# Spreading the y offsets and the masks over their nodes' partitions by DMA through DRAM instead of by TensorE

## The diff under test

The y rows (`xy[:, 1, :]`) and the masks are no longer spread by TensorE into PSUM. SyncE stores each of the two tiles (96 x 512) to a DRAM scratch, waits until it is there, and loads it back three times, once for each third, with each of 24 rows repeated on 5 partitions. ScalarE (`distances_y`) and VectorE (`hats_y`) read the spread rows from SBUF (`y_over`, `mask_over`) instead of from PSUM. The turns of the two PSUM groups are renumbered (from 8 uses a job to 6 after the first), and `distances_y`, `bend_y` and `hats_y` come later in the order of their engines.

```diff
+        y_over, mask_over = s.sb("y_over", [KROWS, THIRDS, N]), s.sb("mask_over", [KROWS, THIRDS, N])
...
+            def spread_rows(Y, X, name, rows, ready, out, over, landed, free):
+
+                n, u = number(Y, X), X % 2
+                sp.wait_ge(set_up, SET_UP)
+                sp.wait_ge(ready, n + 1)
+                sp.dma_start(scratch[name][u], rows).then_inc(out[u], 16)
+                sp.wait_ge(set_up, SET_UP)
+                sp.wait_ge(out[u], 16 * (pairs(Y, X) + 1))
+                if not (isinstance(n, int) and n == 0):
+                    sp.wait_ge(free, n)
+                for third in range(THIRDS):
+                    src = scratch[name][u][32 * third:32 * third + 24, None, :].to_broadcast([24, NI, N])
+                    sp.dma_start(over[:, third, :], src).then_inc(landed[u], 16)
+
+            def spread_y(Y, X):
+                spread_rows(Y, X, "y_rows", xy[:, 1, :], xy_ready, y_out, y_over, y_in, dist_ready)
+
+            def spread_mask(Y, X):
+                spread_rows(Y, X, "mask_rows", mask[:, :], mask_ready, mask_out, mask_over, mask_in, haty_ready)
...
                     sp.wait_ge(x_mm, NJ * n + 1)
                     load_xa(*after(Y, X))
                     load_table(*after(Y, X))
+                    spread_y(*after(Y, X))
+                    spread_mask(*after(Y, X))
                     made = sp.to_reg(2 + n + 1)
                     sp.wait_ge(set_up, SET_UP)
                     sp.wait_ge(x3_ready, made)
...
                     pe.wait_ge(prod_dve, 4 * n + 3)
-                    pe.wait_ge(dist_ready, n + 1)
                     spread_x(0, Y, X, g(0))
                     pe.wait_ge(prod_dve, 4 * n + 4)
-                    pe.wait_ge(haty_ready, n + 1)
                     offsets(*after(Y, X), g(1))
                     pe.wait_ge(moved_ready, 2 * n + 1)
                     spread_x(1, Y, X, g(2))
+                    features(Y, X)
                     pe.wait_ge(xy_ready, n + 2)
                     pe.wait_ge(om_read, n + 2)
-                    spread_y(g(3))
-                    features(Y, X)
-                    pe.wait_ge(prod_dve, 4 + 4 * n + 1)
-                    spread_x(2, Y, X, g(4))
+                    spread_x(2, Y, X, g(3))
                     pe.wait_ge(table_in[X % 2], 16 * THIRDS * (pairs(Y, X) + 1))
                     contract(0, Y, X)
-                    pe.wait_ge(dist_ready, n + 2)
-                    spread_x(3, Y, X, g(5))
+                    pe.wait_ge(prod_dve, 4 + 4 * n + 1)
+                    spread_x(3, Y, X, g(4))
+                    contract(1, Y, X)
                     pe.wait_ge(prod_dve, 4 + 4 * n + 2)
-                    pe.wait_ge(mask_ready, n + 2)
-                    spread_mask(g(6))
-                    contract(1, Y, X)
+                    spread_x(4, Y, X, g(5))
+                    contract(2, Y, X)
                     pe.wait_ge(moved_ready, 2 * n + 2)
-                    spread_x(4, Y, X, g(7))
-                    contract(2, Y, X)
-                    pe.wait_ge(haty_ready, n + 2)
-                    spread_x(5, Y, X, g(8))
+                    spread_x(5, Y, X, g(6))
...
-                nc.scalar.activation(dist[:, :, :], group[0:KROWS, g], ACT.Abs, bias=mem["node_y"][:, :]).then_inc(dist_ready, 1)
+                nc.scalar.activation(dist[:, :, :], y_over[:, :, :], ACT.Abs, bias=mem["node_y"][:, :]).then_inc(dist_ready, 1)
...
-                    distances_y(*then, g(3))
-                    move(1, Y, X)
                     distances_x(0, *then)
                     distances_x(1, *then)
                     slopes_x(0, *then)
+                    move(1, Y, X)
                     distances_x(2, *then)
                     distances_x(3, *then)
                     slopes_x(1, *then)
+                    distances_y(*then)
                     spans(*then)
...
-            def hats_y(Y, X, g, first=False):
+            def hats_y(Y, X, first=False):
                 n, u = number(Y, X), X % 2
-                dve.wait_ge(m_mm, n + 1)
+                dve.wait_ge(mask_in[u], 16 * THIRDS * (pairs(Y, X) + 1))
...
                     inside(*then)
-                    product(2, Y, X, g(4))
+                    product(2, Y, X, g(3))
+                    hats_x(0, *then)
+                    product(4, Y, X, g(5))
+                    hats_x(1, *then)
+                    product(5, Y, X, g(6))
                     bend_y(*then)
-                    hats_y(*then, g(6))
-                    product(4, Y, X, g(7))
-                    hats_x(0, *then)
-                    product(5, Y, X, g(8))
-                    hats_x(1, *then)
+                    hats_y(*then)
                     cover(*then)
                     finish(Y, X)
```

More of the change, by code:

```diff
@@ L1199, in phase_sampling @@
         x3_out = [s.sem(f"x3_out{u}") for u in range(2)]
-        om_mm, y_mm, m_mm, x_mm, fa_mm, c_mm = (s.sem(n) for n in ("om_mm", "y_mm", "m_mm", "x_mm", "fa_mm", "c_mm"))
+        om_mm, x_mm, fa_mm, c_mm = (s.sem(n) for n in ("om_mm", "x_mm", "fa_mm", "c_mm"))
+        y_out, mask_out, y_in, mask_in = ([s.sem(f"{n}{u}") for u in range(2)] for n in ("y_out", "mask_out", "y_in", "mask_in"))
         xy_ready, om_read, rows_near, cols_near, rows_ready, cols_ready = (
@@ L1256, in _ @@
             load_z(0, 1)
+            spread_y(0, 0)
+            spread_mask(0, 0)
             with sp.Fori(0, JOBS_Y) as Y:
@@ L1276, in _ @@
             sp.wait_ge(xa_in[0], 32 * (JOBS // 2 + 1))
+            sp.wait_ge(y_in[0], 16 * THIRDS * (JOBS // 2 + 1))
+            sp.wait_ge(mask_in[0], 16 * THIRDS * (JOBS // 2 + 1))
             sp.wait_ge(table_in[0], 16 * THIRDS * (JOBS // 2 + 1))
@@ L1295, in spread @@
                 return last
[L1297 to L1301, removed]
             def spread_x(j, Y, X, g):
@@ L1337, in _ @@
             offsets(0, 0, 0)
[L1338 to L1342, removed]
             with pe.Fori(0, JOBS_Y) as Y:
@@ L1380, in move @@
             def move(k, Y, X):
-                n, g = number(Y, X), (1 + X + (0, 5)[k]) % 2
+                n, g = number(Y, X), (1 + X + (0, 4)[k]) % 2
                 act.wait_ge(x_mm, NJ * n + BY_POOL[k] + 1)
@@ L1390, in read_offsets @@
                 if not (isinstance(n, int) and n == 0):
-                    act.wait_ge(y_mm, n)
+                    act.wait_ge(set_up, SET_UP)
+                    act.wait_ge(y_out[(X + 1) % 2], 16 * (pairs(Y, X) + X % 2))
                     act.wait_ge(far_ready, NJ * n)
                     act.wait_ge(span_ready, n)
-                    act.wait_ge(m_mm, n)
+                    act.wait_ge(mask_out[(X + 1) % 2], 16 * (pairs(Y, X) + X % 2))
                 nc.scalar.activation(xy[:, :, :], group[0:ROWS3, g, 0:2, :], ACT.Copy).then_inc(xy_ready, 1)
@@ L1422, in spans, with distances_y @@
                 nc.scalar.activation(span[:, :, :], xy[:, :, :], ACT.Abs).then_inc(span_ready, 1)
-            def distances_y(Y, X, g):
+            def distances_y(Y, X):
                 n = number(Y, X)
-                act.wait_ge(y_mm, n + 1)
+                act.wait_ge(y_in[X % 2], 16 * THIRDS * (pairs(Y, X) + 1))
                 if not (isinstance(n, int) and n == 0):
                     act.wait_ge(bent_ready, n)
-                nc.scalar.activation(dist[:, :, :], group[0:KROWS, g], ACT.Abs, bias=mem["node_y"][:, :]).then_inc(dist_ready, 1)
+                nc.scalar.activation(dist[:, :, :], y_over[:, :, :], ACT.Abs, bias=mem["node_y"][:, :]).then_inc(dist_ready, 1)
                 act.wait_ge(dist_ready, n + 1)
@@ L1455, in _ @@
             bounds(0, 0)
-            distances_y(0, 0, 1)
+            distances_y(0, 0)
             for part in range(3):
@@ L1555, in hats_y @@
                 nc.vector.scalar_tensor_tensor(out=hat_y[:, u].rearrange("p t n -> p (t n)"), in0=bent[:, :, :].rearrange("p t n -> p (t n)"),
-                                               scalar=15 / 16, in1=group[0:KROWS, g].rearrange("p t n -> p (t n)"), op0=ALU.min, op1=ALU.mult
+                                               scalar=15 / 16, in1=mask_over[:, :, :].rearrange("p t n -> p (t n)"), op0=ALU.min, op1=ALU.mult
                                                ).then_inc(haty_ready, 1)
@@ L1588, in _ @@
             bend_y(0, 0)
-            hats_y(0, 0, 0, first=True)
+            hats_y(0, 0, first=True)
             hats_x(0, 0, 0)
@@ L2392, in program @@
                "x3": dram("x3", [B, C, TOK + TH * W]), "table": dram("table", [THIRDS, 24, PAD, PAD, C]),
-               "low_om": dram("low_om", [PAD, PAD, OMC]), "rows": dram("rows", [2, P, P]), "rrow": dram("rrow", [3, 32, P])}
+               "low_om": dram("low_om", [PAD, PAD, OMC]), "rows": dram("rows", [2, P, P]), "rrow": dram("rrow", [3, 32, P]),
+               "y_rows": dram("y_rows", [2, ROWS3, N]), "mask_rows": dram("mask_rows", [2, ROWS3, N])}
     with Scope(nc, "mid") as s:
```

## The program it belongs to

```python
om = jnp.einsum('bchw,oc->bohw', z, om_w) + om_b[None, :, None, None]
offset = om[:, :off_ch].reshape(B_, G, K * K, 2, H_, W_)
mask = jax.nn.sigmoid(om[:, off_ch:]).reshape(B_, G, K * K, H_, W_)
...
val = _bilinear(fg, py, px) * mask[:, :, :, None]
wr = dcn_w.reshape(G, CG, CG, K * K)
out = jnp.einsum('bgtchw,goct->bgohw', val, wr) + dcn_b.reshape(1, G, CG, 1, 1)
feat_align = jax.nn.relu(out.reshape(B_, OUT_NC, H_, W_))
return feat_align + feat_arm
```

## The kernel as it stood

| what | value |
|---|---|
| time, median of 3 | 11734.1 us (11586.83 to 11761.79) |
| time of the profiled execution | 11586.93 us |
| its span | 11584.8 us |
| busy over the span | PE 82%, DVE 61%, ACT 50%, POOL 25% |
| mean granted TensorE clock | 0.855 |
| first and last start of a contraction (L1332) | 3750.1 and 9903.2 us |
| DVE L1537 (cover), mean of one | 1.21 us |
| DVE L1582 (last addition, x3), mean of one | 0.42 us |

### Profiler output for the unedited kernel

How to read it: one execution, slowest core, us unless ns; L and a number is a source line. 1 busy time by engine, 2 the same in 40 slices (tenths; PEclk the granted TensorE clock), 3 DMA queues, 4 the chain that set the end, 5 groups by cost and what they waited for, 6 DMA issues and landing times. The chain is left out here.

```text
span 11584.8 us, 226418 instructions
## 1 busy us (share of the span) xinstructions
PE 9525.0 (82%) x74361; PEld 5804.5 (50%) x74362; DVE 7109.6 (61%) x9766; ACT 5827.9 (50%) x7868; POOL 2905.9 (25%) x1766
## 2 busy tenths in 40 slices
PE   9888879888984999999999759999999999536537
PEld 6777754444441555555555425555555555335426
DVE  0777758888872777777777636666666666341242
ACT  2222222222222777777777737777777777331221
POOL 0000023333321333333333313333333333100000
PEclk8555589999995999999999968888889999668769
DMA  4222235555555222222222252222222222313515
GB/s 118 81 77 77 83 99 149 146 145 147 146 134 137 76 76 76 77 73 78 78 77 73 67 122 72 71 71 71 71 72 75 71 71 72 76 35 95 165 44 162
DMA packets 1467717, 1072.65 MB, mean 93 GB/s; under 512 B 963334, under 2 KB 1159286, under 8 KB 1466250
## 3 DMA queue, kind: packets, MB, share of 16 engines
q1 hardware_dynamic: 1446412, 1026.73, 33.0%
q10 hardware_dynamic: 20480, 33.57, 0.9%
HBM read 765.02 MB, written 227.73 MB: 86 GB/s over the span
## 5 line engine op out<-in xcount | busy, mean ns | idle before, releaser
L1573 DVE SCALAR_TENSOR_TENSOR sa_prod<-sa_group,sa_hat_y 120x1536 f32<-120x1536 f32 x1024 | 1795.8, 1754 | 1600.1 <-PE sa_group L1294 1595.9
L1497 POOL TENSOR_TENSOR sa_moved<-sa_moved,sa_hat_y 120x1536 f32<-120x1536 f32 x512 | 1767.0, 3451 | 2868.3 <-ACT sa_moved L1385 2868.3
L1294 PE MATMUL sa_group<-sa_hat_x,sm_sel 32*120 32x512 f32 x9216 | 1851.8, 677 | 195.0 <-issue 181.7
L1332 PEld LDWEIGHTS sa_result<-sa_prod,sa_table 120*64 120x64 f32 x24576 | 1334.5, 137 | 587.5 <-issue 391.7
L1332 PE MATMUL sa_result<-sa_prod,sa_table 120*64 120x128 f32 x24576 | 1554.7, 276 | 0.0
L1385 ACT ACTIVATE sa_moved<-sa_group 120x1536 f32<-120x1536 f32 x512 | 743.3, 1452 | 713.9 <-PE sa_group L1294 713.9
L1438 ACT ACTIVATE sa_far<-sa_xy,sa_node_x 96x512 f32<-96x512 f32 x1548 | 1022.4, 708 | 0.0
L1287 PE MATMUL sa_group<-sm_z,sm_om_w 97*96 97x512 f32 x1548 | 860.6, 700 | 117.0 <-DMA sm_om_w<-low_om_scratch 77.4
L1562 DVE SCALAR_TENSOR_TENSOR sa_hat_x<-sa_far,sa_slope 96x1024 f32<-96x1024 f32 x772 | 934.6, 1211 | 0.1
L750 ACT ACTIVATE ge_sq<-ge_bank 128x512 f32<-128x512 f32 x384 | 229.1, 597 | 1368.0 <-PE ge_bank L644 1084.2
L282 PE MATMUL pr_ppr<-pr_wc,pr_xs 64*128 64x128 f32 x4096 | 780.9, 434 | 149.5 <-DVE pr_pre L337 144.8
(11 more groups left out here) (330 smaller groups left out, 13243.7 us busy)
## 6 DMA issues: line engine op xcount, KB each, us to landing
sa_table<-table_scratch SPq DMA_DIRECT2D x774, 360.0 KB
pr_xs<-in_x SPq DMA_DIRECT2D x512, 128.0 KB, 2.6
ge_xd<-ge_x1T SPq DMA_DIRECT2D x512, 128.0 KB, 2.4
table_scratch<-su_wide SPq DMA_DIRECT2D x72, 648.0 KB
sm_z<-xr_scratch SPq DMA_DIRECT2D x262, 128.0 KB
sa_xa<-xr_scratch SPq DMA_DIRECT2D x258, 128.0 KB, 3.1
sa_xa<-x_scratch SPq DMA_DIRECT2D x258, 128.0 KB, 3.1
st_xs<-in_x SPq DMA_DIRECT2D x256, 128.0 KB, 2.6
```

The lines of the kernel that those rows point to most:

```text
L1294: last = nc.tensor.matmul(group[0:KROWS, g, third, :], sel[strip, :], src(strip), start=True, stop=True)
L1332: last = nc.tensor.matmul(result[C * half:C * half + C, u, 0, P * (k % 2):P * (k % 2) + P], table[:, u, third, 2 * k + j, :], tokens[:, k] ...
L1497: pool.tensor_tensor(moved[:, k], moved[:, k], hat_y[:, u], ALU.mult).then_inc(prod_pool, 1)
L1573: nc.vector.scalar_tensor_tensor(out=prod[:, k].rearrange("p t n -> p (t n)"), in0=group[0:KROWS, g].rearrange("p t n -> p (t n)"), scalar ...
```

## Forecast, written ahead of the run

TensorE bound sampling before; afterwards a ring over SyncE, DMA and VectorE would, at about 27 to 28 us a job against about 23. 256 jobs x 4.3 us added about 1,100 us: 12,750 us, range 12,250 to 13,350.

## On the chip

Change in run time: +12.9%.

The kernel takes 13190.74 us (median of 4 runs, 13186.35 to 13384.18) against 11729.25 us before (11586.83 to 11761.79): ratio 1.129, 95% interval 1.1163 to 1.1418. By the medians it is slower by about 1,460 us.

A forecast was written before the change was run, and what follows sets the result against it.

The forecast's parts named there:

- a ring: Sampling loop: SyncE's queue, DMA and VectorE close a ring, since the x3 store stands behind spreads x3 needs; 27 to 28 us.
- The sum: All parts of the sampling ring added: about 27 to 28 us a job, against about 23 us now.
- the y store with its landing: SyncE's store of the y rows in sampling: 0.7 us to issue, about 4 to land behind 1,080 KB of table.
- The loads and the x3 store: SyncE's issues of x3, z, xa and table in each sampling job: 8.2 us.
- the y spreads: SyncE's issue of three spread loads of the y rows in each sampling job: 2.7 us.
- the mask store with its wait: SyncE's store of the masks in sampling: 0.7 us to issue, 2.5 to 3 to land.
- its spreads and their landing: Three spread loads of the masks in sampling: 2.7 us to issue, 3 to land.
- from the start of `hats_y` to the x3 store: VectorE's end of the sampling job: hat_y 1.75 us, cover 1.21, last addition 0.42, some 0.3 of signals.
- Bytes are no limit: DMA in sampling: an extra 1.9 MB a job roughly doubles the share from 0.31, still no limit.
- The way to a faster kernel: Transfers overlap in sampling, leaving the ring under TensorE's and ScalarE's work, near 19 us a job; faster by over 2%: 0.06.
- the three landings: Landings of y store, mask store and mask spreads in the sampling ring; a faster kernel needs them under 2 us altogether.
- that side: The faster outcome: sampling saves about 3 us a job, ending near 10,950 us; faster by over 2%: 0.06.

## Looking back

### Why the prediction was right

The main cause of the loss is one dependence in the order of SyncE's queue. The store of x3 stands behind the spread masks of the next job, and x3 itself is finished by VectorE only after it has used those masks. So each job pays in series for issuing the loads, two stores with their landings, six spread loads with theirs, and VectorE's last work: 29.38 us, where TensorE had bound the job at 20.91 us in a job at a granted clock of 1.00, and at about 23 us on average. With the x3 store alone issued one job later, all transfers and all engine work kept, the kernel took 11592.39 us instead of 13190.74: the whole loss was gone (ratio to the kernel before 0.9992, 0.9979 to 1.0005; sampling 7,739 us before this move, 6,132 with it, 6,139 in the kernel before the change).

- **That a ring forms and where it closes: right.** The prediction said that SyncE, DMA and VectorE would form a ring through the x3 store, over `hats_y`, which needs the spread masks. The trace shows it link by link; `hats_y` waited for the masks in 257 of its 258 executions, 294.8 us in all.
- **The sum: too small.** It said 27 to 28 us a job and 4.3 us more than before; measured were 29.38 us and 6.25. Two steps went wrong. The terms listed add to 28.2 to 28.7 and were rounded down to "27 to 28", with 27.3 used for the time. And the y store with its landing was put at 4.7 us behind 1,080 KB of table; it took 6.03, of which the landing was 5.4 at the median. With that store moved ahead of the loads it landed in 2.5 us, so standing behind them cost it 2.9 us. The loss in sampling was therefore 1,600 us instead of 1,100. The predicted 12,750 us fell 440 us short of the measured 13,191, which the stated range of 12,250 to 13,350 still held.
- **The other terms: near.** The loads and the x3 store took 8.23 us (8.2 forecast), the y spreads 2.55 (2.7), the mask store with its wait 3.64 (3.2 to 3.7), its spreads and their landing 5.57 (5.7), from the start of `hats_y` to the x3 store 3.36 (3.7).
- **A path that it did not name.** `hats_y` also needs ScalarE's distances of the y rows, and these ended only 1.1 us before the masks were there. That stores and landings add up in series holds for the y rows; the masks' round trip ran beside ScalarE and VectorE and lengthened the ring by 1.1 us. With both row stores and their waits left out (the spreads read other rows, of the same size and shape) SyncE was spared 9.7 us a job, but sampling fell by only 4.6 us a job and the kernel took 12000.5 us: the y rows, loaded right behind the table, reached ScalarE 7.20 us after their issue instead of 5.66.
- **Bytes are no limit: right.** The DMA share was forecast to about double from 0.31; over the longer job it was 0.40. With the x3 store a job later the same bytes moved at 155 GB/s, instead of 120, with a share of 0.53, and the time fell.
- **The way to a faster kernel: only a part of it.** By the prediction TensorE's relief could pay only if the three landings were nearly hidden. The 2.2 us of spreads taken out of TensorE were worth nothing while it waited 7.4 us in the ring. With 5.1 us of TensorE work (18 offsets matmuls in 7.96 us instead of 6 in 2.82) added in that stretch the kernel took 13337.11 us, only 1.1% more. With the x3 store a job later SyncE's own sequence took 22 to 23 us and the kernel was as fast as before. Only with the y store also moved ahead of the loads did the kernel fall to 11371.77 us, ratio 0.974 (0.9596 to 0.9884). The 10,950 us named for that side was not reached even so, because a second chain, from the y distances over the next offsets back to the y spreads, takes 21.57 us.

The wait for the landing is not to be dropped: by the Trainium skill, "DMA: Bandwidth & Descriptors", section "Two DMAs through the same engine are not ordered", only the completion semaphore of a store makes it safe for a later load to read its bytes, whatever queue both are on. No run here tried it without. What may be changed is what the issuing engine does meanwhile, and what stands ahead of the store. The same page of the Trainium skill, section "Queues, rings and completion order", says that each DMA engine consumes the descriptors of a ring in their order. This case agrees: the same 192 KB store landed in 2.5 us ahead of the table and in 5.4 behind it.

### What to carry to other kernels

Before work is moved from an engine to a chain of DMAs, write down the order of the issuing queue as a ring: every wait on it, what comes behind each wait, and whether anything behind is needed by what ends the next wait. If a store of results stands behind a load that those results must first use, move it a turn later; here that one move was worth 1,600 us. A store that something waits for belongs ahead of bulk loads on the queue, but the time it saves is partly paid by the next store behind them.

### What the runs showed of the hardware

- How long a store takes to land depends on what was issued ahead of it: the same 192 KB took 2.5 us ahead of the table, 3.8 us behind the y spreads, 5.4 us behind the table, and 5.3 us behind the table and the y spreads.
- VectorE's operation on two SBUF tiles (`hats_x`) and GpSimd's operation on the same tile (`tip`) slowed each other when they overlapped. In the kernel before, each `tip` ran by itself after its `hats_x` (1.21 us the one, 0.69 the other). After, GpSimd comes late from its product, and its two `tip`s run back to back, the first beside the next `hats_x`: in the timeline 2.32 us for the two and 1.87 for `hats_x`, while the other `hats_x` of the job, with no `tip` beside them, still take 1.21. The means over the run rose from 0.69 to 1.155 and from 1.21 to 1.422 us. The Trainium skill, "GPSIMD Engine Reference", section "Specifications", says that GpSimd shares its SBUF interfaces with VectorE and that they contend when VectorE has two SBUF inputs; the trace agrees. It lies off the ring: VectorE waited 7 us for ScalarE behind it.

Before, and after:

```profile
6020.66 1.21 DVE L1562 SCALAR_TENSOR_TENSOR sa_hat_x<-sa_far,sa_slope 96x1024 f32<-96x1024 f32 x1
...
6022.04 0.69 POOL L1505 TENSOR_SCALAR sa_hat_x<-sa_hat_x,sa_flat_tip 96x512 f32<-96x512 f32 x1 [2.11 <-DVE sa_hat_x L1562]
```

```profile
6029.04 1.87 DVE L1573 SCALAR_TENSOR_TENSOR sa_hat_x<-sa_far,sa_slope 96x1024 f32<-96x1024 f32 x1
...
6029.80 2.32 POOL L1516 TENSOR_SCALAR sa_hat_x<-sa_hat_x,sa_flat_tip 96x512 f32<-96x512 f32 x2
```

- After an idle stretch of 7.4 us TensorE's spread took 2.07 us instead of 1.13, about half speed, and the next matmuls stayed slow until about 6024 us in the job shown. With 7.96 us of matmuls in that stretch it took 1.13 at once. The granted clock over sampling went from 0.79 to 0.90, and the kernel was not faster: here the low clock was a consequence of the waits, not their cause.
